# Graph attention: exponents read in PSUM by VectorE, z scaled in place in the gather buffer

**Trace summary.** One profiled execution on the slowest core, in us unless ns is written; L12 is line 12 of the kernel. 1 busy time (PEld: TensorE's weight loads), 2 busy tenths in 40 slices (PEclk: granted clock), 3 DMA queues, 4 the chain that ended last, 5 costly groups with the idle time before them and its releaser, 6 DMA issues. The chain is left out here.

```text
span 4603.6 us, 56304 instructions
## 1 busy us (share of the span) xinstructions
PE 2808.9 (61%) x15581; PEld 2168.7 (47%) x15581; DVE 2486.5 (54%) x6116; ACT 711.7 (15%) x1247; POOL 2930.5 (64%) x2994
## 2 busy tenths in 40 slices
PE   0555545566566664565626776663776767376766
PEld 0555544444344453343416666431666643165655
DVE  2333344444455552333437676684676759476767
ACT  0000000000000100111222222111222211122221
POOL 0677757777677775777727777323777733477772
PEclk9777777777678886667758878786878889688788
DMA  2222212222122221234424444264444427444441
GB/s 66 61 55 58 55 45 55 55 55 57 48 58 57 58 62 36 84 117 137 164 93 107 107 107 107 82 278 169 106 106 107 106 79 308 158 107 107 106 107 50
DMA packets 211417, 446.69 MB, mean 97 GB/s; under 512 B 110081, under 2 KB 130097, under 8 KB 201851
## 3 DMA queue, kind: packets, MB, share of 16 engines
q0 software_dynamic: 113152, 261.74, 22.0%
q1 hardware_dynamic: 90346, 180.51, 10.4%
q10 hardware_dynamic: 7728, 2.26, 0.2%
HBM read 276.10 MB, written 168.19 MB: 97 GB/s over the span
## 5 line engine op out<-in xcount | busy, mean ns | idle before, releaser
L1463 POOL DMA_INDIRECT att_g<-g_table,c_i x1248 | 1235.6, 990 | 534.4 <-issue 379.3
L647 POOL DMA_INDIRECT conv_g<-h_table,c_src x832 | 788.2, 947 | 300.2 <-issue 240.4
L680 PE MATMUL conv_sums<-conv_oh,conv_g 128*128 128x256 f32 x1664 | 572.9, 505 | 403.0 <-DMA conv_g<-h_table,c_src 375.3
L1492 PE MATMUL att_ps<-att_oh,att_g 128*128 128x128 f32 x2496 | 653.0, 349 | 30.2 <-DVE att_exd L1663 21.0
L680 PEld LDWEIGHTS conv_sums<-conv_oh,conv_g 128*128 128x128 f32 x1664 | 398.0, 250 | 574.7 <-DMA conv_g<-h_table,c_src 477.7
L1493 PE MATMUL att_ps<-att_oh,att_zs 128*128 128x128 f32 x2496 | 562.4, 313 | 0.0
L647 POOL DMA_INDIRECT mean_g<-h_table,c_src x416 | 396.0, 952 | 173.7 <-issue 166.1
L1492 PEld LDWEIGHTS att_ps<-att_oh,att_g 128*128 128x128 f32 x2496 | 464.0, 231 | 80.2 <-issue 46.1
L647 POOL DMA_INDIRECT rel_g<-m_table,c_i x416 | 393.0, 945 | 164.7 <-issue 162.9
L1493 PEld LDWEIGHTS att_ps<-att_oh,att_zs 128*128 128x128 f32 x2496 | 460.6, 230 | 0.0
L682 PE MATMUL mean_sums<-mean_oh,mean_g 128*128 128x128 f32 x832 | 223.2, 361 | 218.7 <-DMA mean_g<-h_table,c_src 208.2
(11 more groups left out here) (303 smaller groups left out, 4560.2 us busy)
## 6 DMA issues: line engine op xcount, KB each, us to landing
g_table<-fuse_st SPq DMA_DIRECT2D x48, 2080.0 KB, 6.4
g_table<-rel_st SPq DMA_DIRECT2D x12, 2080.0 KB
g_table<-acc SPq DMA_DIRECT2D x12, 2080.0 KB, 8.0
att_g<-g_table,c_i POOLq DMA_INDIRECT x1248, 2.8
conv_g<-h_table,c_src POOLq DMA_INDIRECT x832, 2.5
mean_g<-h_table,c_src POOLq DMA_INDIRECT x416, 2.5
rel_g<-m_table,c_i POOLq DMA_INDIRECT x416, 2.4
att_flags<-flag_table SPq DMA_DIRECT2D x78, 64.0 KB
```

The source lines that it names most:

```text
L647: pool.indirect_dma_start(self.g[:, b, j, :], None, self.table, bass.IndirectOffsetOnAxis(ap=self.idx[:, t:t + 1], axis=0)).then_inc(part. ...
L680: ins = mm(self.ps[:, s, 0:2 * WIN], self.g[:, b, j, :], self.oh[:, k, j, :, :].rearrange("p a w -> p (a w)"), start=first, stop=last)
L1463: pool.indirect_dma_start(g[:, k, j, :], None, table, bass.IndirectOffsetOnAxis(ap=n.c_i16[:, t:t + 1], axis=0)).then_inc(part.got[k], 16)
L1492: nc.tensor.matmul(ps[:, s, 0:WIN], g[:, k, j, 0:D], oh[:, k, j, :], start=j == 0, stop=j == TPG - 1, skip_group_check=True)
```

**Timings so far.**

- time, median of 3 runs: 4604.29 us (4601.12 to 4604.66)
- profiled execution: 4605.45 us, span 4603.6 us
- GpSimd busy: 2930.5 us (64%)
- TensorE matmul busy: 2808.9 us (61%)
- VectorE busy: 2486.5 us (54%)
- ScalarE busy: 711.7 us (15%)
- attention gathers on GpSimd: 1248, 1235.6 us busy
- scaling of z on VectorE: 312, 218.3 us busy, mean 700 ns
- copy of the exponents on ScalarE: 78, 16.6 us busy, mean 213 ns

**Reference program.**

```python
z = (h @ W_gat[l]).reshape(n, H, DH)
el = jnp.sum(z * attn_l[l], axis=-1)
er = jnp.sum(z * attn_r[l], axis=-1)
e = jax.nn.leaky_relu(el[src] + er[dst], 0.2)
m = jax.ops.segment_max(e, dst, num_segments=n)
ex = jnp.exp(e - m[dst])
denom = jax.ops.segment_sum(ex, dst, num_segments=n)
alpha = ex / denom[dst]
h_gat = jax.ops.segment_sum(alpha[:, :, None] * z[src], dst, num_segments=n)
```

**Modification.** VectorE reads the exponents from `ex_ps` in PSUM, for the scaling and for the split into BF16 parts. The scaling writes z back to its place in `g`, and TensorE's second multiplication reads it there. The copy `exc`, the buffer `zs` and the semaphore `spread` go; before TensorE turns new exponents into PSUM it waits for the last scaling and the split of the half turn before.

```diff
         er_done, x_ready, x_turned, cut = ph.sem("er_done"), ph.sem("x_ready"), ph.sem("x_turned"), ph.sem("cut")
-        ends_ready, grown, back, spread = ph.sem("ends_ready"), ph.sem("grown"), ph.sem("back"), ph.sem("spread")
+        ends_ready, grown, back = ph.sem("ends_ready"), ph.sem("grown"), ph.sem("back")
         parted = ph.sem("parted")
...
         fac = ph.sb("fac", [P, 2, 2, RING])
-        exc = ph.sb("exc", [P, TPG, RING, H])
         exr = ph.sb("exr", [P, RING, TPG, H])
         exd = ph.sb("exd", [P, 2, RING, TPG, H, DH], BF16)
-        zs = ph.sb("zs", [P, RING, TPG, D])
         ps = ph.ps("ps", [P, RING, 4 * P])
...
                         nc.tensor.matmul(ps[:, s, 0:WIN], g[:, k, j, 0:D], oh[:, k, j, :], start=j == 0, stop=j == TPG - 1, skip_group_check=True)
-                        nc.tensor.matmul(ps[:, s, WIN:2 * WIN], zs[:, s, j, :], oh[:, k, j, :], start=False, stop=j == TPG - 1, skip_group_check=True)
+                        nc.tensor.matmul(ps[:, s, WIN:2 * WIN], g[:, k, j, D:2 * D], oh[:, k, j, :], start=False, stop=j == TPG - 1, skip_group_check=True)
                         mm = nc.tensor.matmul(ps[:, s, 2 * WIN:3 * WIN], exd[:, p, s, j, :, :].rearrange("p h d -> p (h d)"), ohb[:, k, j, :],
...
                     pe.wait_ge(ends_ready, i * 4 + (2 * p + 2))
-                    pe.wait_ge(spread, i * 2 + (p + 1))
+                    pe.wait_ge(scaled, i * 8 + (4 * p + RING))
+                    pe.wait_ge(parted, i * 2 + p)
                     pe.wait_ge(fac_ready, i * 2 + (p + 1))
...
                     nc.scalar.activation(ex[:, :], ex[:, :], ACT.Exp).then_inc(grown, 1)
-                    act.wait_ge(back, i * 2 + (p + 2))
-                    act.wait_ge(scaled, i * 8 + (4 * p + 4))
-                    nc.scalar.copy(exc[:, :, :, :], ex_ps).then_inc(spread, 1)
                     act.wait_ge(gap, i * 4 + (2 * p + 2))
...
                 act.sem_inc(hot_t, 2)
-                act.sem_inc(spread, 1)
                 act.sem_inc(fac_ready, 1)
...
                 def scale(i, p, s):
-                    w = exc[:, :, s, :].unsqueeze(3).to_broadcast([P, TPG, H, DH])
-                    v.tensor_tensor(zs[:, s, :, :].rearrange("p t (h d) -> p t h d", d=DH),
-                                    g[:, RING * p + s, :, D:2 * D].rearrange("p t (h d) -> p t h d", d=DH), w, ALU.mult).then_inc(scaled, 1)
+                    w = ex_ps[:, :, s, :].unsqueeze(3).to_broadcast([P, TPG, H, DH])
+                    z = g[:, RING * p + s, :, D:2 * D].rearrange("p t (h d) -> p t h d", d=DH)
+                    v.tensor_tensor(z, z, w, ALU.mult).then_inc(scaled, 1)
...
                         add(*before(i, p), 2)
-                    dve.wait_ge(spread, i * 2 + (p + 2))
+                    dve.wait_ge(back, i * 2 + (p + 2))
                     scale(i, p, 0)
-                    w = exc[:, :, :, :].rearrange("p t s h -> p s t h")
+                    w = ex_ps.rearrange("p t s h -> p s t h")
                     split = exd[:, p, :, :, :, :]

```

**Estimate beforehand.** GpSimd's gathers were taken to bound the attention passes. Taking the scaling's 25 us off the time of the kernel before gave 4579 us, 0.55% less, with a range of 4568 to 4593 us.

**Outcome.** The edit saved 0.51% of the run time.

The changed kernel took 4577.8 us (median of 5 runs, 4573.95 to 4580.11) beside 4601.12 us for the kernel before (5 runs, 4595.41 to 4604.66): a ratio of 0.9949, with a 95% interval of 0.9934 to 0.9963, or 23.3 us less. 4579 us was forecast, from 4568 to 4593 us.

A forecast was written before the change was run, and what follows sets the result against it.

The forecast's parts named there:

- The gathers set the pace: Three attention passes: GpSimd's 416 gathers each never wait for a buffer, so time comes off only where a gather gets shorter.
- The share of 25 us: Scaling of z: its part of the gathers' excess, estimated as 0.23 / 0.50 of 55 us, 25 us.
- an excess of 55 us: All 1248 gathers: their mean of 990 ns lies 44 ns above the median of 946, 55 us together.
- the 1 us below: Tail of each attention pass: dropping ScalarE's copy and its two hand-overs saves about 1 us for all three.
- The backward scan's share stays: Backward scan of 1.21 us: it stretches a gather by 0.27 us in one half turn, and the change leaves that.
- A PSUM operand doesn't slow VectorE: VectorE's scaling: reading exponents from PSUM costs nothing, judged by the one-hot build's 0.64 us per instruction.
- The copy and the in-place write bring next to nothing: Attention passes: dropping ScalarE's copy (0.21 us) counts only in the tails, about 1 us; writing z in place adds no wait.
- The strongest way to the other side: In-place scalings still hold gathers, all four of a half turn hitting one: 54 us more, 4658 us.

**Why the prediction was right.**

**The main cause.** The attention passes are as long as GpSimd's row of gathers, and a gather that begins while VectorE scales z with both inputs in SBUF is held: it ends later by what is left of the scaling, less about 0.13 us. In the kernel before, 82 gathers were held by it for 25.2 us in sum. The change moved one input, the exponents, to PSUM: none is held any more, the gathers' busy time fell from 1235.6 to 1210.4 us, and the kernel's from 4601.12 to 4577.8 us. With that operand alone moved, and ScalarE's copy, its hand-overs and the separate buffer of scaled z kept, the kernel took 4573.16 us beside 4597.97 for the kernel before. With that operand taken back to SBUF, together with the copy that feeds it, and z still scaled in place, it took 4607.74 us. The prediction tied a hold to operations with both inputs and the output in SBUF; the output lay there in all these kernels, so no run shows whether it matters.

Of who holds whom, the Trainium skill (SBUF — State Buffer, section "Who interferes with whom") says that a VectorE instruction with two SBUF inputs contends with a GpSimd instruction that reads SBUF, and one with at most one SBUF input, outside certain modes, doesn't. By that rule the scaling should stop holding gathers with its exponents in PSUM and the build should start with its iota in SBUF. The traces agree: from 82 held gathers to none, and from none to 148. A gather, which takes its row numbers from SBUF, thus behaves like a GpSimd instruction of that kind.

**The gathers set the pace: right.** In every kernel all but the first gather of each pass follow 0.30 us behind the one before and never wait for a buffer, and the time moved with the gathers, nearly one to one:

| kernel | gathers' busy us, against before | time us, against before |
|---|---|---|
| the change | -25.2 | -23.3 |
| the change, exponents of the scaling back in SBUF | +10.8 | +9.8 |
| before, exponents of the scaling in PSUM | -26.9 | -24.8 |
| the change, iota of the build in SBUF | +8.3 | +8.8 |
| the change, scan's second input in PSUM | -54.5 | -49.8 |

Times are differences between the medians of a kernel and of the kernel before in the same comparison; busy times come from one profile each. The last kernel leaves out a part of each segment in the maximum, in a scan of the same length.

**The share of 25 us: right, with luck.** The prediction split an excess of 55 us by a single half turn, 0.23 us for the scaling and 0.27 us for the scan. The whole trace gives 25.2 and 27.9 us. Both holds of that half turn were smaller than the mean of their kind (0.31 and 0.39 us); that their ratio was nearly that of the whole was luck, since what a half turn loses depends on where its operations fall between the gathers. The kernel with the exponents back in SBUF lost 37.7 us to the same scalings. A split read from one half turn would have been worth a check over all of them. The terms, 25 us and the 1 us below, come to 4578 us from 4604.29; the forecast of 4579 us leaves the 1 us out.

**The backward scan's share stays: right within 2 us.** It held 72 gathers in both kernels, for 27.9 us before and 29.8 us after. Those 2 us were balanced by a term that the prediction left out: the first subtraction of the split into BF16 parts held 36 gathers for 1.7 us in the kernel before, with both inputs in SBUF, and none in the changed kernel, with one in PSUM. Whether the operand or its new place between the gathers did this isn't shown: with the scaling's operand alone moved, it held none either.

**A PSUM operand doesn't slow VectorE: right for the long operations.** The scaling went from 700 to 686 ns, and a one-hot build took 683 ns with the iota in PSUM and 687 ns with it in SBUF. The prediction's 0.64 us for a build was half of a pair whose two operations overlap. The first cast of the split, of 64 columns, became slower when it read PSUM, 433 ns against 302, which the prediction left out. Over 78 of these VectorE works 10 us longer, but it later waits for landed rows anyway (3.5 us at the median half turn of the changed kernel), and the time shows nothing of it.

**The copy and the in-place write bring next to nothing: right.** The kernel with the scaling's operand alone moved came to 0.9945 of the kernel before (0.9928 to 0.9962), the whole change to 0.9949 (0.9934 to 0.9963). The estimated 1 us at the ends of the passes is too small to be seen in these, so no run shows it.

**The strongest way to the other side**, 54 us more, needed scalings that still hold gathers and a shift of phase that makes all four of a half turn hit one. The first part didn't happen with the exponents in PSUM. The second is real, but smaller: with the scaling's exponents in SBUF and the split reading PSUM, 123 gathers were held by the scalings instead of 82, by one or two of the four in nearly every half turn and never by all four, and the kernel was 9.8 us slower than before.

**What to carry to other kernels.**

When indirect gathers from GpSimd set the pace, compare their mean with their median. Here the difference times their number, 55 us, was nearly all taken by VectorE, and the timeline told by which operations. Putting one of two inputs in PSUM freed the gathers at no cost to the long operations of this kernel. It is worth most for the operation that is long and falls where gathers begin. Size such a gain over the whole trace, since the phase decides how many gathers are met, and a small edit elsewhere can shift it.

**What the runs showed of the hardware.**

- A held gather ends a fixed time after the operation that holds it. In the kernel before, its hold is what is left of the operation at the gather's start, less about 0.13 us for the scaling and less about 0.19 us for the backward scan, however early or late the held gather began.
- A few hundredths of a microsecond decide. In the kernel before, 70 gathers began within 0.025 us before or after the start of a scaling, and none was held. The 31 scalings among these that began with the gather or just before it took 0.735 us on average instead of 0.68. In the kernel with the scaling's exponents back in SBUF, gathers that began 0.07 to 0.10 us into the scaling were held for 0.47 to 0.50 us. The Trainium skill (SBUF — State Buffer, section "SBUF: two separate sides") says that of a VectorE instruction with two SBUF inputs and a GpSimd instruction that reads SBUF, the one that starts first keeps the port pair they share until it ends, and the other waits. Here the 148 scalings of the kernel before that began 0.1 to 0.8 us into a gather took 0.68 to 0.71 us, as long as the others, and weren't held for the rest of the gather's 0.95 us, so for gathers the traces differ from it.
- Short operations with both inputs in SBUF hardly count: those of 64 columns (0.22 to 0.29 us) account for 2.2 us of holds in the whole kernel before.
